# Conv block with dilated attention and an MLP: the next image's input goes into the storage of the normalised input, and the normalisation runs chunk by chunk

**Profile.** The page is one execution under the profiler, slowest core; times in us unless marked ns, Lnnn a source line. Parts: engine busy times, 40 slices in busy tenths (PEclk is TensorE's granted clock), DMA queues, the critical chain, the costliest instruction groups (busy, mean ns, idle before and its releaser), DMA issues.

```text
span 4823.9 us, 113210 instructions
## 1 busy us (share of the span) xinstructions
PE 4039.0 (84%) x35576; PEld 2437.8 (51%) x35576; DVE 3663.3 (76%) x7343; ACT 3079.5 (64%) x5980; POOL 2915.8 (60%) x3717
## 2 busy tenths in 40 slices
PE   2889997799489999779948999978985799986897
PEld 1357765344236766534423667643332477764343
DVE  4767776699677777579966777758996677775898
ACT  0478887455248888745525888864553588885554
POOL 0357778466336777746623777865662377784665
PEclk6999999899699999989979999989997999998998
DMA  4044443000114444300011444420001244441000
GB/s 164 4 96 99 98 105 79 31 22 26 59 21 97 100 98 100 88 13 26 26 50 33 99 102 98 98 75 13 26 27 50 51 98 101 98 99 57 22 26 23
DMA packets 474252, 313.15 MB, mean 65 GB/s; under 512 B 264932, under 2 KB 453344, under 8 KB 470240
## 3 DMA queue, kind: packets, MB, share of 16 engines
q1 hardware_dynamic: 473696, 306.31, 24.9%
HBM read 148.18 MB, written 74.60 MB: 46 GB/s over the span
## 4 chain that ended last, share of the span: by engine, by line
PE 50%; ACT 18%; DVE 12%; issue 11%; POOL 4%; SPq 2%; DMA 2%; ACTq 0%; DVEq 0%; POOLq 0%
PE bank L1014 8%; PE bank L902 7%; PE bank L1027 6%; PE bank L998 6%; DVE bank L1350 4%; PE bank L917 4%; ACT work L1454 3%; ACT work L1453 3%; PE bank L886 3%; ACT room L1460 2%; ACT keys L1491 2%; ACT work L1496 2%; ACT work L1473 2%; PE bank L814 2%; PE bank L908 2%
## 5 line engine op out<-in xcount | busy, mean ns | idle before, releaser
L670 POOL TENSOR_TENSOR work<-work 100x512 f16<-100x512 f32 x836 | 966.4, 1156 | 550.5 <-ACT work L1454 509.3
L1350 DVE SCALAR_TENSOR_TENSOR bank<-keys,dw_w,bank 128x512 f32<-128x512 f32 (+2 forms) x1696 | 1175.2, 704 | 98.3 <-PE bank L1014 45.8
L917 PE MATMUL bank<-n,qkv_w 128*128 128x512 f16 x2352 | 582.0, 384 | 81.9 <-DVE keys L1253 41.3
L1231 DVE TENSOR_REDUCE mx<-bank 128x4 bf16<-128x400 f32 x836 | 480.7, 575 | 153.8 <-PE bank L859 135.7
L1014 PE MATMUL bank<-keys,room 128*128 128x512 f16 (+1 forms) x2304 | 544.5, 382 | 12.7 <-POOL keys L609 12.3
L1027 PE MATMUL bank<-room,keys 128*128 128x512 f16 (+2 forms) x1728 | 409.0, 377 | 157.8 <-POOL room L616 151.3
L1241 DVE TENSOR_TENSOR work<-bank,rec 64x128 f32<-64x128 f32 x1672 | 482.7, 289 | 40.5
L1460 ACT ACTIVATE room<-bank 4x512 f16<-4x512 bf16 x836 | 493.4, 590 | 22.3 <-PE bank L865 1.9
L1453 ACT ACTIVATE work<-bank 100x512 f16<-100x512 f32 x836 | 495.3, 593 | 15.0 <-PE bank L886 4.1
L658 POOL COPY work<-keys 128x400 f16<-128x400 f16 x836 | 443.9, 531 | 96.2 <-DVE keys L1253 96.2
L1454 ACT ACTIVATE work<-bank 100x512 f32<-100x512 f32 x836 | 498.3, 596 | 0.0
(11 more groups left out here) (161 smaller groups left out, 7653.8 us busy)
## 6 DMA issues: line engine op xcount, KB each, us to landing
work<-vimg SPq DMA_DIRECT2D x836, 101.6 KB
vimg<-work SPq DMA_DIRECT2D x384, 130.0 KB, 2.6
room<-work SPq DMA_DIRECT2D x512, 64.0 KB, 2.0
room<-work SPq DMA_DIRECT2D x288, 72.0 KB, 2.1
g<-x_dram SPq DMA_DIRECT2D x8, 2048.0 KB, 10.1
room<-work SPq DMA_DIRECT2D x512, 32.0 KB, 2.0
room<-x_dram SPq DMA_DIRECT2D x56, 256.0 KB, 3.1
out_dram<-room SPq DMA_DIRECT2D x56, 256.0 KB, 2.2
```

The lines of the kernel that those rows point to most:

```text
L670: nc.gpsimd.tensor_tensor(ph[n % 3][:, 1], pb[n % 3], ph[n % 3][:, 0], ALU.subtract).then_inc(weights_low, 1)
L917: last = mm(to[:, :], qkv_w[:, s0, task.r - 1, k, col:col + P], n1[:, s1, k, y:y + (QB - 1) * r + 1:r, :], start=(m == 0), stop=(m == 5))
L1350: last = v.scalar_tensor_tensor(sums, win, dw_w[:, m, k:k + 1], sums, ALU.mult, ALU.add)
```

**Timings so far.**

| what | value |
|---|---|
| time, median of 3 runs (lowest to highest) | 4820.01 us (4816.23 to 4825.82) |
| the profiled execution: its time / its span | 4825.77 us / 4823.9 us |
| busy: PE / DVE / ACT / POOL | 4039.0 (84%) / 3663.3 (76%) / 3079.5 (64%) / 2915.8 (60%) us |
| chain of waits that ended last | PE 50%, ACT 18%, DVE 12%, issue 11%, POOL 4% |
| granted clock of TensorE, mean | 0.933 |
| transfer `g<-x_dram`, 2048 KB each, from issue to landing (median) | 10.1 us, 8 of them |
| end of the first image: last products of the MLP that read `n1` (L998) | start 1227.84 us, 1.46 us long |
| end of the first image: its last output transfers issued (L496) | 1264.72 us |
| start of the second image: transfers of its input issued (L546) | 1268.89 us |
| start of the second image: keys cleared on POOL (L700) | 1265.70 us, 8.27 us long |

**Computes.**

```python
def _gn(v, G=32, eps=1e-5):                      # group norm: 32 groups of 8 channels, one image at a time
    g = v.reshape(B_, G, C_ // G, H_, W_)
    return ((g - mean(g)) / sqrt(var(g) + eps)).reshape(v.shape)

x0 = _gn(x)
n1 = layernorm_c(x0) * ln1_w + ln1_b
t1, t2, t3 = (x0 + window_attention(n1, qkv_i, proj_i, dilation=i) for i in (1, 2, 3))
xc1 = relu(bn(conv1x1(x0, tc_conv_w) + tc_conv_b))
pool = relu(bn(conv1x1(mean(x0, axis=(2, 3)), tc_pool_w)))       # one vector of 256 an image
tr = relu(bn(conv1x1(concat([xc1, t1, t2, t3, broadcast(pool)]), tc_trans_w) + tc_trans_b))
out = x + tr + mlp(layernorm_c(tr) * ln2_w + ln2_b)              # 1x1, gelu, 3x3 depthwise, gelu, 1x1
```

**Patch.** The input of an image no longer goes to `g` but to `xs`, a 32-bit view of `n1`'s storage. For the images after the first it is issued in the strip before the last, once the last product that reads `n1` is made. DVE's statistics read `xs`; the normalisation reads `xs` and writes `g`, in eight chunks of two operations in place of two operations over all 4096 columns, and counts `g_ready` up after each chunk, on which ACT's `high` waits. The pooled mean is made ahead of the chunks under a semaphore of its own. On PE, the second product of the pooled branch (`pool_out`) moves behind chunk 1 of the front; on DVE, the three operations that read it move behind the front. SP's loop runs over three images and the fourth is written out.

```diff
+        xs = n1[:].rearrange("p s a r w -> p (s a r w)").bitcast(F32).rearrange("p (t n) -> p t n", t=CT)
 ...
+            def input_in(b):
+                for t in range(CT):
+                    sp.dma_start(xs[:, t, :], xv[b, :, t, :]).then_inc(x_in, 16)
+
-            def residual(b, s, k0, k1):
+            def residual(b, s, k0, k1, ahead=False):
                 sp.wait_ge(fin_done, (b * TAIL_STRIPS + s) * CT + START)
                 row = s * CH_ROWS - 1 + k0
                 for t in range(CT):
                     sp.dma_start(xr[:, t, k0:k1, :], x4[b, :, t, bass.ds(row, k1 - k0), :]).then_inc(xr_in, 16)
+                if ahead:
+                    sp.wait_ge(c1_ready, (b + 1) * NCH * HT + START)
+                    input_in(b + 1)
                 sp.wait_ge(fin_done, (b * TAIL_STRIPS + s + 1) * CT + START)
 ...
-            with sp.Fori(0, B) as b:
-                sp.wait_ge(setup_v, 3)
-                sp.wait_ge(fin_done, b * TAIL_STRIPS * CT + START)
-                for t in range(CT):
-                    sp.dma_start(g[:, t, :], xv[b, :, t, :]).then_inc(x_in, 16)
+            def image(b, last):
                 sp.wait_ge(out_sent, b * (TAIL_STRIPS * CT * 16) + START)
 ...
-                with sp.Fori(1, NCH) as s:
+                with sp.Fori(1, NCH - 1) as s:
                     residual(b, s, 0, CH_ROWS)
+                residual(b, NCH - 1, 0, CH_ROWS, ahead=not last)
                 residual(b, NCH, 0, 1)
+            input_in(0)
+            with sp.Fori(0, B - 1) as b:
+                image(b, False)
+            image(B - 1, True)
 ...
             def gn_and_pool(b):
 ...
-                pe.wait_ge(g_ready, b + 1 + START)
+                pe.wait_ge(pg_ready, b + 1 + START)
                 pe.wait_ge(pw_in, (b + 1) * 48)
 ...
                 last.then_inc(pool_ready, 1)
+            def pool_out(b):
                 pe.wait_ge(pool_done, b + 1 + START)
 ...
                         own_part(c)
+                    if c == 1:
+                        pool_out(b)
 ...
-                        last = v.bn_stats(st[:, t, c, :], g[:, t, c * CHUNK:(c + 1) * CHUNK])
+                        last = v.bn_stats(st[:, t, c, :], xs[:, t, c * CHUNK:(c + 1) * CHUNK])
 ...
-                v.tensor_tensor(pin, mv[:, :, 0], gm, ALU.subtract)
-                for t in range(CT):
-                    last = v.tensor_scalar(g[:, t, :], g[:, t, :], gr[:, t:t + 1], gnb[:, t:t + 1], ALU.mult, ALU.subtract)
-                step(last)
-                v.tensor_tensor(pg, pin, gr, ALU.mult).then_inc(g_ready, 1)
+                step(v.tensor_tensor(pin, mv[:, :, 0], gm, ALU.subtract))
+                v.tensor_tensor(pg, pin, gr, ALU.mult).then_inc(pg_ready, 1)
+                for c in range(NCH):
+                    for t in range(CT):
+                        cols = slice(c * CHUNK, (c + 1) * CHUNK)
+                        last = v.tensor_scalar(g[:, t, cols], xs[:, t, cols], gr[:, t:t + 1], gnb[:, t:t + 1], ALU.mult, ALU.subtract)
+                    last.then_inc(g_ready, 1)
                 dve.wait_ge(pool_ready, b + 1 + START)
 ...
+            def branch_bias(b):
 ...
                 dve.wait_ge(tbias_ready, b + 1 + START)
                 step(v.tensor_tensor(tb3, bank[7][:, 16:18], bias0, ALU.add))
 ...
             with dve.Fori(0, B) as b:
                 group_norm(b)
                 front(b)
+                branch_bias(b)
 ...
-                    if c == 0:
-                        act.wait_ge(g_ready, b + 1 + START)
+                    act.wait_ge(g_ready, at(c + 1))
```

More of the change, by code:

```diff
@@ L384, in build @@
         affine_done, n1_high = sem("affine_done"), sem("n1_high")
-        g_high, g_low, xc_low = sem("g_high"), sem("g_low"), sem("xc_low")
+        pg_ready, g_high, g_low, xc_low = sem("pg_ready"), sem("g_high"), sem("g_low"), sem("xc_low")
         n_done, n1_done = sem("n_done"), sem("n1_done")
@@ L1058, in _ @@
         def _(dve):
-            for q in (stats, g_ready, pool_done, tb3_done, rs_done, n_done, n1_high, n1_done, acc_init, *freed, max_done,
+            for q in (stats, pg_ready, g_ready, pool_done, tb3_done, rs_done, n_done, n1_high, n1_done, acc_init, *freed, max_done,
                       rec_done, norm_done, tap_done, res_done, fin_done, rs2_done,
@@ L1180, in group_norm, with step @@
                 v.tensor_scalar(pv_, pv_, 0.0, None, ALU.max).then_inc(pool_done, 1)
+                return cnt[0]
+            def branch_bias(b):
+                cnt = [GN_STEPS - 2]
+                def step(ins):
+                    cnt[0] += 1
+                    ins.then_inc(gn_chain, 1)
+                    dve.wait_ge(gn_chain, b * GN_STEPS + (SETUP + cnt[0]))
                 dve.wait_ge(tbias_ready, b + 1 + START)
@@ L1184, in group_norm @@
                 v.tensor_tensor(tb3, tb3, V["tc_bn3_b"], ALU.add).then_inc(tb3_done, 1)
-                return cnt[0]
             GN_STEPS = 13
@@ L1376, in _ @@
             with dve.Fori(0, B) as b:
-                assert group_norm(b) == GN_STEPS
+                assert group_norm(b) == GN_STEPS - 2
                 front(b)
+                branch_bias(b)
                 attention(b)
```

**After the run.** Change in run time: -1.5%.

The changed kernel takes 4746.29 us (median of 4 runs, 4742.04 to 4755.28) against 4818.39 us (4816.23 to 4825.82) for the kernel before: 72.1 us less, a ratio of 0.985 with a 95% interval of 0.9832 to 0.9869. The profiled execution took 4755.28 us, 70.5 us less than the profiled one of before, so the two traces hold nearly the whole gain.

The account below looks back on a forecast made before the run. The prediction took the serial chain between images as the bound: 3 x 14.2 + 4 x 5.5 = 65 us saved gives 4755, plus 2 us for hold-ups gives 4757 us, between 4743 and 4778.

Parts of the forecast that it names:

- the head: From the statistics' start to the front's first products: 25.3 us before, 17.9 forecast, so 7.4 us saved at all four images.
- Between two images nothing overlaps: One serial chain joins PE's last product of an image to the front's first of the next; its savings are the kernel's.
- the pooled branch's second product: On PE, moved from ahead of the front to inside it: 1.87 us paid back there, which leaves 5.5 saved per image.
- The input was forecast to land long before it is needed: Released by the last read of n1 at 1229.3, with 10.1 us of transfer, landed near 1240, well before 1264.69.
- DVE's way back to its loop's top: Between images, shows once the input wait goes: 2.7 us, after ACT's 2.18, so 14.2 us saved at three of four images.
- Two microseconds: Allowance in all for DVE's remaining chunks and POOL's low halves holding each other up; up to 20 in the range.
- The way to the other side: Granted clock 1.5% under the mean of 0.933 elsewhere, costing 72 us and ending near 4827; chance of slower 0.02.

**Why the forecast was right, and where its terms were off.**

The forecast was 4757 us, from 4743 to 4778; 4746.3 was measured. That is 72 us saved where 63 had been forecast, and 1.6 us of the 10.7 between the two times are the base, 4820.0 in the forecast and 4818.4 in the comparison. The main cause of the gain is the wait for the next image's input: with the load moved into the MLP's strip 7, into storage whose last reader has passed, DVE's idle time between two images fell from 16.92, 17.21 and 17.00 us to 2.85, 3.42 and 3.14. That is 41.7 us in the traces, and with the load alone moved the kernel took 4778.6 us, 40.3 us under the 4818.9 of before. The rest is the shorter way from an image's statistics to the front's first products (the head): 17.98 us in place of 25.3, 29.3 us over four images.

- "Between two images nothing overlaps, so what the chain loses the kernel gains." This held. The two halves of the change, each tried alone, saved 40.3 us (the early load) and 26.5 us (the normalisation in chunks, with the pooled branch's second product moved), 66.8 of 72.1.
- The input was forecast to land long before it is needed, since it is released by the last product that reads `n1`. It was issued at 1221.48 and took 10.1 us, and the statistics start at 1259.50. The MLP stages, beside which it now moves, took 1418.0 us in all and 1420.2 before.
- DVE's way back to its loop's top was put at 2.7 us after ACT's 2.18, giving 14.2 us at each of three images. It measured 2.85 to 3.42, giving 13.9. The profile puts it under "issue", where nothing that it shows is waited for. In the gap from 1256.6 to 1259.6 five packets on the instruction queues, of all engines together, move 0.05 MB. The Trainium skill, page "Runtime: NRT & Kernel Launch", section "Instruction fetch mechanics", says that a taken branch to a page outside the fetched window forces a fetch before the engine goes on. The trace is in line with this, with these five packets beside the 2.85 us of "issue", but no run here took the branch away, and the packets are not told apart by engine, so the cause is not shown. In the kernel before, six such packets (0.06 MB) move in the three microseconds after image one, while DVE waited for the input anyway.
- The head was forecast 7.4 us shorter at each image, and was 7.3. Its parts were summed to 17.9 us but add up to 17.75, and 17.98 was measured: 13.05 to the normalisation (12.85 forecast), 1.11 to ACT's first half (0.9), 1.40 from there to POOL (1.4) and 2.42 from there to PE (2.6). With the normalisation alone put back to two whole operations the head measured 21.55 us: 3.75 us come from taking the pooled branch out of PE's way and 3.6 more from the chunks. The two do not simply add: with the chunks there and the product alone put back ahead of the front, the head was 26.29 us and the kernel took 4775.4 us.
- The term that was mis-sized is the pooled branch's second product, which the forecast had "paid back inside the front" at 1.87 us an image. Behind chunk 1 it takes 0.95 us, at a granted clock of 1.00 (2.4 GHz), where ahead of the front it took 1.87 at 0.50 (1.2 GHz). It overlaps the products on either side of it, and PE in the kernel before had waited 0.29 us at that place for ACT. So from chunk 1's first products to chunk 2's it is 12.04 us (1291.61 to 1303.65) where the kernel before has 11.67 (1320.78 to 1332.45). It costs 0.4 us an image, 1.5 in all and not 7.5. Those 6 us are more than half of the 10.7 by which the forecast was too high. The two rows of the changed kernel:

```profile
1302.84 0.95 PE L793 MATMUL bank<-ps,room 128*128 128x1 f32 x8
...
1303.65 1.89 PE L812 MATMUL bank<-room,centre 128*128 128x512 f16 x8
```

- Two microseconds were allowed for DVE's chunks and POOL's low halves holding each other up. They do, but hardly on the path: POOL's first low half takes 2.29 us in place of 2.12. DVE pays instead. Two of its sixteen operations take 2.35 and 2.34 us while the others take 0.54, so the sixteen take 11.00 us where two whole ones took 4.73. That costs nothing, since DVE has to wait for the first chunk's standard deviation from ACT anyway, and still sits idle for 2.85 us before it. The two microseconds were not needed.
- The way to the other side was a lower granted clock elsewhere, 1.5% less and 72 us. It didn't come: the attention's four stages took 2434.5 us before and 2435.1 after. The mean granted clock of the profiled executions rose from 0.933 to 0.937. Without the 71 us that fell away at 0.50, a mean of 0.933 becomes about 0.939, so the shorter gaps are enough for that. The changed kernel's other three executions had 0.940 to 0.942; a slightly higher clock elsewhere can't be excluded for these, which have no trace.

The views by window of the stretch between images one and two, first of the kernel before, then of the changed one; the columns are the stretch, its length, the busy times and counts of PE, PEld, DVE, ACT and POOL, the granted clock, the share of the transfers and GB/s:

```profile
1264.70:1306.92 42.22, 4.18 (x18) 4.01 (x19) 20.00 (x33) 3.67 (x6) 12.46 (x3) 0.50 0.33 127
```

```profile
1256.65:1277.48 20.83, 2.44 (x10) 2.28 (x11) 16.57 (x35) 3.67 (x6) 10.69 (x3) 0.50 0.18 57
```

The clock is 0.50 in both; what shrank is the stretch. Of its 20.83 us DVE is now busy for 16.57, and 9.59 of these are the statistics, so the largest part left to shorten there is the statistics and no longer a wait; no run tried it. The chain of waits of the changed kernel (start, length, what) has the same as its longest part:

```profile
1256.44 2.93 issue
1259.50 2.55 DVE work L1168 x5
1262.05 0.44 issue
1262.49 6.62 DVE work L1168 x11
...
1272.63 0.93 DVE g L1191 x2
...
1274.19 0.62 ACT room L1433
1275.06 2.30 POOL room L697
1277.48 3.60 PE bank L812 x8
```

What stays open: executions of the kernel before differ by up to 15 us. In the six traces (the two kernels and the four variants between them) a front takes 96.3 to 96.8 us where 3.2 to 4.3 us of it are at the clock of 0.50, and 97.9 to 98.8 where 7.9 to 9.4 are, and fronts of both kinds occur in one execution. Why is not shown, and the few microseconds by which the forecast, the traces and the medians still differ are not assigned.

**What to carry to other kernels.**

Before a load waits for the storage it has always gone to, look for a tile of the same size whose last reader passes earlier: here that took 42 us of waiting away without a byte more of storage. When a long operation at the head of a chain is cut into chunks, look at what else stands in order ahead of the chunk's consumer: with the chunks but without moving the small product behind them, the way from the statistics to the front's first products was the longest of all (26.3 us, against 25.3 in the kernel before). And price a piece that moves at the clock and in the gap of the place it goes to, not at what it took where it stood.

**What the runs showed of the hardware that was not expected.**

A DVE operation can wait for the whole of a POOL operation, however small it is itself. In the kernel before, a step on 128x2 numbers took 2.05 us beside POOL's low half (its subtraction that makes the lower 16-bit half of a chunk); with POOL idle, in the changed kernel with the normalisation made whole again, it took 0.17. In the changed kernel two of the sixteen chunk operations took 2.35 and 2.34 us beside POOL's two operations of 2.29 and 2.30, the others 0.54. Not every operation is held: the step just before, which reads one of its inputs from PSUM (`bank`), took 0.16 us beside the same POOL operation. POOL's two operations run from 1300.91 to 1305.11, the first of them 2.12 us long. DVE's three steps in the kernel before:

```profile
1301.43 0.16 DVE L1178 TENSOR_TENSOR ps<-bank,small 128x2 f32<-128x2 f32 x1 [2.04 <-PE bank L774]
1301.62 1.43 DVE L1179 TENSOR_TENSOR ps<-ps,vec 128x2 f32<-128x2 f32 x1
1303.09 2.05 DVE L1180 TENSOR_SCALAR ps<-ps 128x2 f32<-128x2 f32 x1
```

The summary line of the changed kernel's chunk operations over the whole run (minimum, median and maximum in ns) shows it:

```profile
L1191 DVE TENSOR_SCALAR g<-n,ps x64: 532/536/2348, 111.5 to 3610.4; 128x512 f32<-128x512 f32 x64
```

The Trainium skill, page "SBUF — State Buffer", section "Who interferes with whom", says that a Vector instruction in a 2-port mode, which `tensor_scalar` can enter, contends with GpSimd, and that one with two inputs in SBUF contends with a GpSimd instruction that reads SBUF. For the 2-port modes it says that whoever issues first has the shared ports for its whole instruction and the other is fully blocked. The trace agrees: in the kernel before, the step on two SBUF inputs (1301.62 us, 1.43 long) and the `tensor_scalar` after it (1303.09, 2.05 long) end within 0.1 us of POOL's two operations. So in that kernel some 3.1 us of the pooled branch (1.43 + 2.05 less twice 0.16) were this wait at each image. No row of waits names it, because it is counted as busy time of the operation that is held up.
